# Where the second layer's weights are split, and when the first rows are loaded

## The diff under test

The twelve pieces of layer 2's W are no longer split in the setup but in edge layer 1: six in its first six turns, six in turns 34 to 39. A piece is loaded in one turn behind the carried row, gets its ScalarE pass in the next and its VectorE pass in the one after. The setup's own passes stand at other places, one memset is left to the branch for unsorted edges, which these inputs do not take. The first two blocks of rows of the dense stage are loaded during the setup, and that stage waits for its vectors only where it first uses them. Comments in the diff name the place.

```diff
+        early = ExitStack()
+        scope = early
+        EARLY = 2
+        X_early = [sb(f"X{j}", [P, G, D]) for j in range(EARLY)]
+        s_x_early = [nc.alloc_semaphore(f"n_x{j}") for j in range(EARLY)]
...
-            STAGES = 8
+            STAGES = 7
...
-            pieces = [(w[l], l, side, c) for l in range(L) for side, w in enumerate((Wsrc, Wdst)) for c in range(KC)]
+            pieces = [(w[0], 0, side, c) for side, w in enumerate((Wsrc, Wdst)) for c in range(KC)]
...
                 # setup, SyncE, after the loads of the biases
+                for j in range(EARLY):
+                    eng.dma_start(X_early[j][:, :, :].rearrange("p g d -> p (g d)"),
+                                  x[j * P * G:(j + 1) * P * G, :].rearrange("(p g) d -> p (g d)", g=G)).then_inc(
+                        s_x_early[j], 16)
...
                 # setup, ScalarE
-                for n in range(STAGES):
+                for n in range(len(pieces)):
                     high(n)
                 eng.wait_ge(s_ct, 1)
...
                                ACT.Copy).then_inc(s_ca, 1)
-                for n in range(STAGES, len(pieces)):
-                    high(n)
...
                 # setup, VectorE: the memset goes into the branch for unsorted edges
-                eng.memset(vrow[:, :], 2.0 * NO_NODE + 1.0).then_inc(s_pad, 1)
...
-                for n in range(6):
+                for n in range(8):
                     low(n)
                 eng.wait_ge(s_win, 48)
...
-                for n in range(6, STAGES):
-                    low(n)
                 eng.wait_ge(s_bload, 16 * (2 * L + 1))
...
                                        aw2[:, :, 0:1].broadcast_to([P, KC, F]), ALU.mult))
+                for n in range(8, len(pieces)):
+                    low(n)
                 eng.wait_ge(s_ca, 3)
...
                 eng.wait_ge(s_cd, 21)
-                for n in range(STAGES, len(pieces)):
-                    low(n)
...
                 # dense stage, SyncE
-                    if (b := i.of(2)).inside(NB):
+                    if (b := i.of(2)).inside(NB) and not (b.fixed and b.r < EARLY):
...
                 # dense stage, VectorE: the mean of ln_b[1] and its wait for the vectors
-                eng.wait_ge(s_vec, 80)
                 eng.memset(mean_b[:, :], 0.0).then_inc(s_sumb, 1)
-                eng.tensor_reduce(sum_b[:, :], norm_b[1][:, :], AX_X, ALU.add).then_inc(s_sumb, 1)
...
+                def bias_mean():
+                    eng.wait_ge(s_vec, 80)
+                    eng.tensor_reduce(sum_b[:, :], norm_b[1][:, :], AX_X, ALU.add).then_inc(s_sumb, 1)
...
                     if (b := i.of(-2)).inside(NB):
+                        if b.fixed and b.r == 0:
+                            bias_mean()
...
 # edge layer (layer 1 of 2 only: first)
+    early, late = TURN - 2, ET // TURN * TURN - TURN + 2
+    pieces = 2 * KC
+    stage = [sb(name(f"stage{j}"), [P, D]) for j in range(2)] if first else None
+    def piece(i):
+        if not first or not i.fixed:
+            return None
+        if 0 <= i.r < early:
+            return i.r
+        if late <= i.r < late + pieces - early:
+            return i.r - late + early
+        return None
...
                 # SyncE, behind the carried row
                 eng.dma_start(HS[t.slot(4)][0:1, 0:D], GA[(t.r - 1) % 2][0:1, :]).then_inc(s_carry[t.slot(4)], 16)
+            if (n := piece(i)) is not None:
+                wait(eng, s_wlo, n - 1)
+                side, c = divmod(n, KC)
+                eng.dma_start(stage[n % 2][:, :], w_next[side][c * P:(c + 1) * P, :]).then_inc(s_wload[n % 2], 16)
...
                 # ScalarE, behind the copies of hs
+            if (n := piece(i.of(-1))) is not None:
+                side, c = divmod(n, KC)
+                eng.wait_ge(s_wload[n % 2], 16 * (n // 2) + 16)
+                eng.activation(W_next[side][0][:, c, :], stage[n % 2][:, :], ACT.Copy, scale=W_SCALE).then_inc(s_whi, 1)
...
                 # VectorE, between the weights' first row and the wait for the carried row
                 eng.tensor_tensor(HS[c][0:1, D:V], HS[c][0:1, D:V], srow[:, (t.r - 1) % 2, :], ALU.mult).then_inc(
                     s_w0, 1)
+            if (n := piece(i.of(-2))) is not None:
+                side, c = divmod(n, KC)
+                eng.wait_ge(s_whi, n + 1)
+                eng.scalar_tensor_tensor(W_next[side][1][:, c, :], stage[n % 2][:, :], W_SCALE, W_next[side][0][:, c, :],
+                                         ALU.mult, ALU.subtract).then_inc(s_wlo, 1)
+            if (t := i.of(-2)).inside(ET):
+                c = t.slot(4)
                 eng.wait_ge(s_w0, t.n + 1)
                 eng.wait_ge(s_carry[c], t.turn(4) * 16 + 16)
```

More of the change, by code:

```diff
@@ L409, in _ @@
                     eng.tensor_scalar(bound[:, :], colf[:, 0, :], 2.0, 1.0, ALU.mult, ALU.add).then_inc(s_v, 1)
+                    eng.memset(vrow[:, :], 2.0 * NO_NODE + 1.0).then_inc(s_pad, 1)
+                    eng.wait_ge(s_pad, 5)
                     eng.wait_ge(s_row, 16)
@@ L526, in _ @@
                 eng.wait_ge(s_cd, 21)
-                for n in range(STAGES, len(pieces)):
-                    low(n)
         end_phase()
-        with ExitStack() as scope:
-            X = [sb(f"X{j}", [P, G, D]) for j in range(8)]
+        taken.extend(s_x_early)
+        with early, ExitStack() as scope:
+            X = X_early + [sb(f"X{j}", [P, G, D]) for j in range(EARLY, 8)]
             Y = [sb(f"Y{j}", [P, G, D]) for j in range(8)]
@@ L551, in gat_and_quantised_ffn @@
             s_vec = sem("n_vec")
-            s_x = [sem(f"n_x{j}") for j in range(8)]
+            s_x = s_x_early + [sem(f"n_x{j}") for j in range(EARLY, 8)]
             s_hout = [sem(f"n_hout{j}") for j in range(8)]
@@ L653, in _ @@
                 eng.wait_ge(s_new, 4)
-                eng.wait_ge(s_vec, 80)
                 eng.memset(mean_b[:, :], 0.0).then_inc(s_sumb, 1)
-                eng.tensor_reduce(sum_b[:, :], norm_b[1][:, :], AX_X, ALU.add).then_inc(s_sumb, 1)
-                eng.wait_ge(s_sumb, 2)
-                eng.tensor_scalar(mean_b[:, 0:1], sum_b[:, :], -1.0 / D, None, ALU.mult).then_inc(s_sumb, 1)
-                eng.wait_ge(s_sumb, 3)
+                eng.wait_ge(s_sumb, 1)
+                def bias_mean():
+                    eng.wait_ge(s_vec, 80)
+                    eng.tensor_reduce(sum_b[:, :], norm_b[1][:, :], AX_X, ALU.add).then_inc(s_sumb, 1)
+                    eng.wait_ge(s_sumb, 2)
+                    eng.tensor_scalar(mean_b[:, 0:1], sum_b[:, :], -1.0 / D, None, ALU.mult).then_inc(s_sumb, 1)
+                    eng.wait_ge(s_sumb, 3)
                 def body(i):
@@ L806, in gat_and_quantised_ffn @@
                                 ffn_table=ffn_table, inv_step=step1[:, 1:2],
-                                tile_rows=tile_rows, split=(True, False)),
+                                W_next=W[1], w_next=(Wsrc[1], Wdst[1]), tile_rows=tile_rows, split=(True, False)),
                            x if layer == 0 else h_table, x, W[layer], bias,
@@ L978, in name @@
         return f"L{layer}_{x}"
+    W_next, w_next = s["W_next"], s["w_next"]
+    early, late = TURN - 2, ET // TURN * TURN - TURN + 2
+    pieces = 2 * KC
+    assert pieces <= 2 * early and (ET - LEAD) // TURN * TURN < late and late + early <= ET + TAIL - 1
+    stage = [sb(name(f"stage{j}"), [P, D]) for j in range(2)] if first else None
[7 more added lines that the diff above has]
+        return None
     XS = [sb(name(f"XS{j}"), [P, D]) for j in range(NXS)]
@@ L995, in edge_layer @@
     so = sb(name("so"), [P, 4, 2])
-    junk_sum = sb(name("junk_sum"), [P, D], BF16)
+    junk_sum = sb(name("junk_sum"), [P, D], BF16) if final else None
     attn_v, w_v, b_v = sb(name("attn_v"), [P, D]), sb(name("w_v"), [P, D]), sb(name("b_v"), [P, D])
@@ L1039, in edge_layer @@
     s_soput = [one(f"soput{j}") for j in range(4)]
+    s_wload, s_whi, s_wlo = [one(f"wload{j}") for j in range(2)], one("whi"), one("wlo")
     block = scope.enter_context(nc.Block())
```

## The program it belongs to

```python
def gatv2_layer(x, Ws, bs, Wd, bd, attn, src, dst):
    hs = (x @ Ws + bs).reshape(N, H, HD)
    hd = (x @ Wd + bd).reshape(N, H, HD)
    e = leaky_relu(hs[src] + hd[dst], 0.2)
    logits = einsum('ehd,hd->eh', e, attn)
    ex = exp(logits - segment_max(logits, dst)[dst])
    alpha = ex / segment_sum(ex, dst)[dst]
    out = segment_sum(alpha[..., None] * hs[src], dst)
    return elu(out).reshape(N, D)

# N = 10000, D = 768, H = 8, 2 layers, 5000 edges sorted by dst
h = layernorm(x)
for l in range(2):
    h = layer_norm(gatv2_layer(h, Wsrc[l], ..., src, dst) + h, ln_w[l], ln_b[l])
x = x + layer_norm(h, on_w, on_b)
x = x + quantised_ffn(layernorm(x))     # 768 -> 48 -> 768
```

## Baseline

| what | before |
|---|---|
| median of 3 runs | 2091.82 us (2082.61 to 2092.31) |
| the profiled execution, time | 2083.06 us |
| its span | 2081.3 us |
| mean granted TensorE clock | 0.835 |
| PE / DVE / ACT / POOL busy | 1641.4 / 1745.8 / 1469.4 / 668.6 us |
| DMA | 355.78 MB, mean 171 GB/s |

### One profiled run, no edit

How to read it: one execution, slowest core, us unless ns; L and a number is a source line. 1 busy time by engine, 2 the same in 40 slices (tenths; PEclk the granted TensorE clock), 3 DMA queues, 4 the chain that set the end, 5 groups by cost and what they waited for, 6 DMA issues and landing times. The chain is left out here.

```text
span 2081.3 us, 30926 instructions
## 1 busy us (share of the span) xinstructions
PE 1641.4 (79%) x8099; PEld 814.5 (39%) x8099; DVE 1745.8 (84%) x3609; ACT 1469.4 (71%) x3573; POOL 668.6 (32%) x755
## 2 busy tenths in 40 slices
PE   0146667667749999999999459999999999706887
PEld 0012212122225555555555235555555555404454
DVE  6599999999726898899889727998999999847997
ACT  3699999999636677776767424667777777647885
POOL 0000000000054555555552132456655555340000
PEclk9755555555569999999999679999999999957987
DMA  5668777776465565666564075698888788338995
GB/s 187 212 192 238 233 229 241 224 235 212 120 153 115 129 141 131 135 142 140 135 143 106 36 174 119 126 150 148 168 152 167 156 167 159 72 67 282 349 339 215
DMA packets 359804, 355.78 MB, mean 171 GB/s; under 512 B 293495, under 2 KB 304816, under 8 KB 359682
## 3 DMA queue, kind: packets, MB, share of 16 engines
q1 hardware_dynamic: 321666, 228.95, 42.4%
q0 software_dynamic: 34560, 116.03, 23.5%
q10 hardware_dynamic: 3456, 9.44, 1.3%
HBM read 161.26 MB, written 123.90 MB: 137 GB/s over the span
## 5 line engine op out<-in xcount | busy, mean ns | idle before, releaser
L1158 PE MATMUL L_pZ<-W,L_hT 128*128 128x384 f16 x5760 | 994.8, 327 | 0.0
L1158 PEld LDWEIGHTS L_pZ<-W,L_hT 128*128 128x128 f16 x5760 | 538.4, 98 | 389.6 <-issue 59.6
L642 PE MATMUL pX<-X,ident 128*128 128x384 f32 x320 | 260.0, 915 | 0.0
L640 PE MATMUL pX<-bias,pick 15*128 15x384 bf16 x160 | 77.9, 487 | 215.9 <-DVE Y L672 183.4
L775 ACT ACTIVATE junk_sq<-Y,minus 128x768 bf16<-128x768 f32 x240 | 220.5, 920 | 4.4 <-DVE minus L717 4.4
L623 POOL DMA_DIRECT2D Y<-norm_b x40 | 34.0, 850 | 511.3 <-ACT Y L764 511.3
L1281 ACT ACTIVATE L_GA<-L_pA,L_rs 128x96 f32<-128x96 f32 x720 | 167.5, 347 | 4.6 <-DVE L_rs L1374 4.4
L1258 ACT ACTIVATE L_HS<-L_pZ 128x384 f32<-128x384 f32 x160 | 76.7, 481 | 129.1 <-PE L_pZ L1158 129.0
L640 PEld LDWEIGHTS pX<-bias,pick 15*128 15x128 bf16 x160 | 15.7, 98 | 387.1 <-issue 284.6
L1154 PE MATMUL L_pZ<-bias,pick 15*128 15x384 bf16 x320 | 105.3, 329 | 68.8 <-DMA L_hT<-L_XH 68.8
L1134 POOL DMA_INDIRECT h_table<-L_U,L_idx_o x40 | 41.6, 1039 | 208.6 <-DVE L_U L1415 208.6
(11 more groups left out here) (213 smaller groups left out, 3684.4 us busy)
## 6 DMA issues: line engine op xcount, KB each, us to landing
X<-in_x_dram SPq DMA_DIRECT2D x39, 768.0 KB, 6.1
h_table<-Y SPq DMA_DIRECT2D x39, 768.0 KB, 10.1
x_table<-Y SPq DMA_DIRECT2D x39, 768.0 KB, 8.9
fX<-x_table SPq DMA_DIRECT2D x39, 768.0 KB, 5.3
out_dram<-fO SPq DMA_DIRECT2D x39, 768.0 KB
Y<-norm_b POOLq DMA_DIRECT2D x40, 384.0 KB, 8.9
L_KR<-tile_rows SPq DMA_DIRECT2D x80, 64.0 KB
L_hT<-L_XH SPq DMA_TRANSPOSE x320
```

The costliest lines, as they stand in the source:

```text
L640: eng.matmul(pX[:, g, h, 0:HALF], pick[:, 2 * L, :], bias[:, h * HALF:(h + 1) * HALF], start=True, stop=False)
L642: op = eng.matmul(pX[:, g, h, 0:HALF], ident[:, :], X[c][:, g, h * HALF:(h + 1) * HALF], start=False, stop=True)
L1158: op = eng.matmul(pZ[:, h, 0:HALF], hT[side][part][slot][:, c, :], W[side][wpart][:, c, h * HALF:(h + 1) * HALF], start=False, stop=c == K ...
```

## Expected

Where the change acts first, only VectorE and the loads were taken to bound the kernel. Gains of 10 and 8.5 us less 1.5 us made 17 us, hence 2074 us, range 2062 to 2085 us.

## On the chip

Run time went down by 0.93%.

| what | before | after |
|---|---|---|
| median | 2091.82 us (2082.61 to 2096.48, 11 runs) | 2069.89 us (2062.11 to 2084.63, 11 runs) |
| ratio, 95% interval | | 0.9907 (0.9888 to 0.9926) |
| the profiled execution, time | 2083.06 us | 2084.63 us |
| its span | 2081.3 us | 2082.9 us |
| mean granted TensorE clock | 0.835 | 0.855 |

The kernel became 0.93% faster, 19.4 us of 2091.82 by the ratio. The two profiled executions do not show that: the one of after is the slowest of its eleven. So its trace has to be read stage by stage, and not by its span.

A forecast was written before the change was run, and what follows sets the result against it.

The forecast's parts named there:

- The setup's end: Setup: VectorE's chain ends near 42.7 us, the setup with the second weight table's transfers at about 49 us, 10 us gained.
- The start of the dense stage: Dense stage: ScalarE starts with the stage, 10.6 us sooner; the third block arrives behind the vectors, so 8.5 us count.
- The pieces in edge layer 1: Edge layer 1: TensorE sets the pace, 1.05 us per turn fits one VectorE pass; last two or three pieces cost 1-2 us.
- The rival: Edge layer 1: passes and loads stretch every turn they are in, 19.6 us, time about 2095 us; chance of slower 0.04.
- The sum: Whole kernel: 18.5 us gained at the start, minus 1.5 us given back in edge layer 1, makes 17 us.

## Looking back

### Why the prediction held, and where its sizes were off

**The main cause.** The gain was won before the first row was normalised. The first VectorE pass of the dense stage that needs the norm vectors went from 79.12 to 57.35 us, 21.8 us, by two savings that do not overlap. With the move of the split into edge layer 1 alone the kernel took 2074.43 us against 2088.26, and the dense stage began at 47.36 us instead of 60.05. With only the first two blocks of rows loaded during the setup, and the vectors waited for where they are first used, it took 2080.75 us, and the way from the stage's begin to that pass shrank from 19.1 to 10.4 us.

**The setup's end.** The prediction had the setup end with the transfers of the second weight table at about 49 us, 10 us sooner. The mechanism was right and the size too small: the next stage began at 46.88 us, 13.2 us sooner, and at 48.44 us, 11.6 us sooner, in a second trace of the same kernel. Two terms were mis-sized. The first is the way from VectorE's last step to the next stage. With 42.7 us forecast for that step and 49 for the setup's end it is 6.3 us, and the stage would begin some 1.0 us later still, as it did before behind VectorE's last pass (60.05 against 59.06); measured, the whole way took 6.0 us in both traces. The second is the arrival of the edge tables, which the 42.7 us left out. They were cast 11.2 us behind the first pass over W before (23.31 against 12.09), and 9.9 and 10.2 us behind it after the change; why they came sooner is open. VectorE's chain so ended at 40.9 and 42.4 us. The 1.5 us between these two are not the change's: the first pass over W itself began at 12.02 us in one trace and at 13.28 in the other.

**The start of the dense stage.** Forecast: ScalarE starts with the stage, but only 8.5 of the 10.6 us count, since the third block still lands where the first did. Measured: 8.6 us with the early rows alone, and ScalarE idle for 2.4 us before the third block. Right in mechanism and size. The vectors bound VectorE only a little (0.75 us of waiting), as the first two turns of 8.2 us nearly hide them. The last of the five vectors was there at 56.2 us and the third block at 58.1 us, 9.3 and 11.2 us after the first of these transfers was issued at 46.88 us; before, the first block was there 10.9 us after it.

**The pieces in edge layer 1.** Forecast: free while TensorE sets the pace, 1 to 2 us at the end. Measured: 557.29 us from the first to the last product with twelve pieces and 557.28 without any, and 1.6 us in the tail, which fell back to 33.68 us (33.55 before) when the last pieces were put two turns sooner. VectorE's idle time in a turn, 1.05 us of 14, had room for a pass, which took 0.94 us and not the forecast 0.88. In the tail two passes stood on the chain and each made TensorE wait longer for VectorE, the last time 5.44 us instead of 4.69. The Trainium skill, "Perfetto Trace Analysis", section "Optimization Strategies", asks to look for the engines that hold up the matmuls where TensorE is idle; this case is its other half, work added where TensorE was busy 50.00 of 50 us, and it cost nothing measurable. At the layer's end, where TensorE did wait for VectorE, the trace agrees with it: there an added pass of 0.94 us cost 0.8 us.

**The rival**, that every turn with a piece is stretched, 19.6 us in all, did not happen: from the first to the last product, four traces with twelve pieces took 557.26 to 558.04 us, and two without any took 557.28 and 558.30.

**The sum.** 18.5 us were forecast for the start and 21.8 measured; 1.5 us were to be given back, and 3.7 us were (1.2 us up to edge layer 1's first product, 0.8 us before the last product, 1.6 us in the tail, 0.1 us between the layers), so that 18.1 us were left at edge layer 2. The 0.8 us need not be the pieces' doing: with the early rows alone, and no piece in the layer, that stretch was even longer, 558.30 us. The 1.2 us up to edge layer 1 were not in the forecast and are not explained: 0.9 to 1.2 us were lost there in four of the five traces of the change and its parts, and 0.7 us gained in the fifth. So the sum comes near the measured gain partly by luck: 3.3 us too little at the start and 2.2 us too little given back cancel for the most part. The forecast 17 us stand beside 19.4 us by the ratio, with 15.5 to 23.4 us as its interval. The 2074 us named are 4 us above the measured median of 2069.89. The range of 2062 to 2085 us takes in all eleven executions (2062.11 to 2084.63 us).

### What to carry to other kernels

Work that prepares a later stage can go where another engine sets the pace and the one that does the work has the idle time of one pass in each turn; read that from the windows of exactly those turns, and keep it out of the last turns, where the pace-setter has run out of work and every pass lies on the chain. When a setup is shortened, ask in turn what else was waiting for its end: here the first rows could be loaded under it, which was worth another 8.6 us. And where executions of one kernel spread by 1%, compare landmarks of the traces stage by stage, never the two spans.

### What the runs showed of the hardware

One and the same kernel spread from 2062.11 to 2084.63 us in eleven executions. In the slowest, 19 us of that lay in edge layer 2 (602.88 us against 583.97 in another execution), where gather-adds landed after up to 12.8 us with a median of 6.3; in the other the latest took 7.6 us. Six turns stood out, with 16.4 to 21.3 us instead of 14.66, and in the longest TensorE stood for 6.4 us. TensorE's waits of over 0.9 us sum to 11.6 us, and part of the rest is the clock: behind the longest wait it was granted 0.50 (1.2 GHz), and eighteen products took 5.20 us there instead of 3.10. What made these transfers late is open: no run here isolated it.
